# Reset and update gate of a GRU step summed and passed through the sigmoid separately

### Which function is being tuned?

```python
gi = x @ W_ih + b_ih
gh = h @ W_hh + b_hh
i_r, i_z, i_n = jnp.split(gi, 3, axis=-1)
h_r, h_z, h_n = jnp.split(gh, 3, axis=-1)
r = jax.nn.sigmoid(i_r + h_r)
z = jax.nn.sigmoid(i_z + h_z)
n = jnp.tanh(i_n + r * h_n)
h_new = (1.0 - z) * n + z * h
```

### Which lines change?

The sum over the parts of both gates, one instruction before, becomes two of half the size: that of the reset gate where it stood, that of the update gate behind the transposition of the candidate's product. The sigmoid, one instruction 32 wide before, becomes two 16 wide, each released by its own sum. The scan that makes `na` waits for the reset gate's sigmoid alone; the two small VectorE instructions behind it, which read the update gate, wait for the second sigmoid.

```diff
-        r_new, z_new, n_new = rz[:, :, GROUP - 1:GROUP], rz[:, K * B:, GROUP - 1:GROUP], na[:, :, GROUP - 1:GROUP]
+        r_new, z_new, n_new = rz[:, 0:K * B, GROUP - 1:GROUP], rz[:, K * B:, GROUP - 1:GROUP], na[:, :, GROUP - 1:GROUP]
             def gru_rz(t):
-                act.wait_ge(S["rz_pre"], t + 1)
-                run(r_new.rearrange("p a o -> p (a o)"), pre[:, :, :].rearrange("p m b -> p (m b)"),
-                    ACT.Sigmoid, scale=1 / PS).then_inc(S["rz_done"], 1)
+                act.wait_ge(S["r_pre"], t + 1)
+                run(r_new.rearrange("p a o -> p (a o)"), pre[:, 0:K].rearrange("p m b -> p (m b)"),
+                    ACT.Sigmoid, scale=1 / PS).then_inc(S["r_done"], 1)
+                act.wait_ge(S["z_pre"], t + 1)
+                run(z_new.rearrange("p a o -> p (a o)"), pre[:, K:].rearrange("p m b -> p (m b)"),
+                    ACT.Sigmoid, scale=1 / PS).then_inc(S["z_done"], 1)
...
                 dve.wait_ge(S["now_in"], t + 1)
-                V.tensor_reduce(pre[:, :, :], terms, AX, ALU.add).then_inc(S["rz_pre"], 1)
+                V.tensor_reduce(pre[:, 0:K], terms[:, 0:K], AX, ALU.add).then_inc(S["r_pre"], 1)
                 dve.wait_ge(S["gates_mm"], t * 2 + 2)
                 link(V.transpose(rows_n, bank_g[1][:, 0:P].rearrange("p (g q s) -> p g q s", q=4, s=2)))
-                dve.wait_ge(S["rz_done"], t + 1)
+                V.tensor_reduce(pre[:, K:], terms[:, K:], AX, ALU.add).then_inc(S["z_pre"], 1)
+                dve.wait_ge(S["r_done"], t + 1)
                 V.tensor_tensor_scan(pairs["na"], pairs["r"], pairs["seq_n"], 0.0, ALU.mult, ALU.add
                                      ).then_inc(S["n_pre"], 1)
-
+                dve.wait_ge(S["z_done"], t + 1)
                 tt_(seq_h[:, :, 1:2], z_new, hh[:, :, 1:2], ALU.mult)
                 link(ts_(omz[:, :, 1:2], z_new, -AS, AS, ALU.mult, ALU.add))
                 dve.wait_ge(S["n_done"], t + 1)
```

More of the change, by code:

```diff
@@ L355, in adaln_ffn_kernel @@
             setup_dve zero_set const_set warm wih_hi whh_hi b2_hi b1_mm b1_hi l0_hi wih_split whh_split b1_split b2_split l0_split moe_lo moe_hi
-            bias_zero bi_sum bi_ready bias_hi bias_row h_hi h_new h_ready gates_mm now_in rz_pre n_pre rz_done n_done gru_chain h_kept
+            bias_zero bi_sum bi_ready bias_hi bias_row h_hi h_new h_ready gates_mm now_in r_pre z_pre n_pre r_done z_done n_done gru_chain h_kept
             x_hi x_split gi_mm gi_done grid_chain grid_a grid_r grid_hi
```

### What did one profiled run look like?

One profiled execution on the slowest core, in us unless ns is written; L12 is line 12 of the kernel. 1 busy time (PEld: TensorE's weight loads), 2 busy tenths in 40 slices (PEclk: granted clock), 3 DMA queues, 4 the chain that ended last, 5 costly groups with the idle time before them and its releaser, 6 DMA issues.

```text
span 1902.0 us, 95597 instructions
## 1 busy us (share of the span) xinstructions
PE 1730.2 (91%) x41062; PEld 1165.8 (61%) x41062; DVE 1298.2 (68%) x5787; ACT 779.6 (41%) x2713; POOL 299.5 (16%) x599
## 2 busy tenths in 40 slices
PE   6888888878889999989799999989799999988998
PEld 5777677666566666656566666655566666654444
DVE  6888788887667777767677777767567677753323
ACT  5655566543234444432233434332234343422443
POOL 2222222221211111121211111121211111121001
PEclk8999999999999999999999999999999999999999
DMA  7435444455326677425336676435246666349994
GB/s 257 143 145 194 172 168 168 153 186 143 123 86 192 202 214 213 142 85 158 114 96 203 189 226 202 142 80 168 81 124 201 198 197 197 114 116 348 376 361 147
DMA packets 176689, 334.06 MB, mean 176 GB/s; under 512 B 46448, under 2 KB 46600, under 8 KB 176264
## 3 DMA queue, kind: packets, MB, share of 16 engines
q1 hardware_dynamic: 171144, 311.17, 51.4%
q0 software_dynamic: 5120, 16.78, 2.7%
HBM read 263.10 MB, written 64.78 MB: 172 GB/s over the span
## 4 chain that ended last, share of the span: by engine, by line
PE 68%; DVE 16%; ACT 6%; issue 5%; SPq 3%; DMA 1%; another core or an unknown queue 1%; DVEq 0%; POOL 0%; ACTq 0%
PE bank_g L675 15%; PE bank L903 15%; PE bank_g L680 12%; PE bank_g L691 9%; PE bank L923 7%; DVE xt L1360 5%; DVE na L1366 3%; DVE pre L1362 3%; ACT rz L1041 3%; DVE hs_early L1372 3%; ACT seq_h L1041 3%; PE bank L717 2%; PE bank L899 1%; PE bank_l L909 1%; PE bank L885 1%
## 5 line engine op out<-in xcount | busy, mean ns | idle before, releaser
L1750 POOL COPY hxs<-hs 128x32 f16<-128x32 f16 x512 | 223.7, 437 | 1377.5 <-DVE hs L1380 1377.5
L1041 ACT ACTIVATE rz<-pre 128x32 f32<-128x32 f32 x512 | 126.0, 246 | 741.4 <-DVE pre L1362 736.2
L675 PE MATMUL bank_g<-whh,hs_early 128*32 128x256 f16 x8192 | 319.8, 276 | 119.5 <-DVE hs_early L1372 118.6
L1360 DVE STREAM_TRANSPOSE xt<-bank_g 128x256 f32<-128x256 f32 x512 | 231.1, 451 | 216.5 <-PE bank_g L680 199.5
L675 PEld LDWEIGHTS bank_g<-whh,hs_early 128*32 128x32 f16 x8192 | 171.9, 96 | 315.7 <-DVE hs_early L1372 309.2
L691 PE MATMUL bank_g<-whh,hs 128*32 128x128 f16 x16384 | 328.6, 220 | 13.2 <-issue 13.1
L903 PE MATMUL bank<-wm,wih 128*128 128x512 f16 x1272 | 310.7, 382 | 5.3 <-issue 4.0
L680 PE MATMUL bank_g<-whh,hs 128*32 128x256 f16 x8192 | 314.5, 274 | 0.1
L691 PEld LDWEIGHTS bank_g<-whh,hs 128*32 128x32 f16 x16384 | 259.9, 97 | 19.3 <-issue 17.1
L680 PEld LDWEIGHTS bank_g<-whh,hs 128*32 128x32 f16 x8192 | 204.4, 96 | 23.0 <-DVE hs L1380 3.4
L1041 ACT ACTIVATE seq_h<-na 128x16 f32<-128x16 f32 x512 | 114.8, 224 | 231.3 <-DVE na L1366 231.3
(11 more groups left out here) (234 smaller groups left out, 2064.1 us busy)
## 6 DMA issues: line engine op xcount, KB each, us to landing
wm<-moe_split SPq DMA_DIRECT2D x318, 512.0 KB, 4.6
wm<-in_w_moe SPq DMA_DIRECT2D x32, 768.0 KB, 5.4
moe_split<-wm SPq DMA_DIRECT2D x32, 768.0 KB, 5.1
wih<-x_rows SPq DMA_DIRECT2D x58, 256.0 KB, 4.7
y_rows<-wih SPq DMA_DIRECT2D x58, 256.0 KB, 4.7
whh<-moe_split SPq DMA_DIRECT2D x24, 512.0 KB
gi<-moe_split SPq DMA_DIRECT2D x18, 512.0 KB, 6.7
xr<-in_x SPq DMA_DIRECT2D x16, 512.0 KB, 4.4
```

Source lines behind the costliest of these rows:

```text
L675: mm(out_strip(0, j, 2 * P), early_cols[:, 8 * B * k:8 * B * (k + 1)], strip(whh[:, 1, k, 0:2 * D], j), start=(k == 0), stop=False)
L1041: return nc.scalar.activation(dst, src, func, **kw)
L1360: link(V.transpose(rows, bank_g[0][:, 0:2 * P].rearrange("p (m c) -> p m c", c=32)))
L1750: Q.tensor_copy(hxs[:, par, :, :, :, col].rearrange("p s k b -> p s (k b)"), hs_new).then_inc(S["h_kept"], 1)
```

### How fast was the old version?

| | before |
|---|---|
| median of 3 runs | 1906.26 us |
| profiled execution, its own time | 1903.8 us |
| its span in the profile | 1902.0 us |
| TensorE matmul busy | 1730.2 us (91%) |
| VectorE busy | 1298.2 us (68%) |
| ScalarE busy | 779.6 us (41%) |
| granted TensorE clock | 0.991 of full speed |
| chain that ended last: TensorE, VectorE, ScalarE | 68%, 16%, 6% |

### What did the forecast say?

The GRU loop, closed by hs_early, was taken as the bound, with TensorE waiting in 208 of 512 steps. 208 x 0.06 = 12 us plus 4 us for the others made 1906 + 16 = 1922 us, range 1907 to 1940.

### Faster or slower?

The edit hardly moved the run time (+0.30%).

The changed kernel takes 1909.83 us (median of 40 runs) where the kernel before takes 1903.54 us (median of 41 runs). One of the 40 took 8554.94 us and is no part of the comparison; without it the median is 1909.80. The ratio is 1.0030, 95% interval 1.0025 to 1.0036: slower by about 6 us. The forecast was slower by 16 us, 1922 for 1906 us, with 1907 to 1940 as its range. The measured time lies inside that range and the way was right, but the change is less than half as large as forecast. Of the 12 us between 1922 and 1910, 2.7 lie in the base: the median of 3 runs from which the forecast started was 1906.26 us.

What follows compares the result with a forecast made beforehand.

Steps and rivals of the forecast that it cites:

- the update gate's spare time: In the step shown, omz is ready at 1001.45 and hs_early starts at 1001.65: 0.20 us to spare before the change.
- the forecast delay of 0.06 us: In the GRU loop, omz ends near 1001.67, so hs_early begins at 1001.71 instead of 1001.65.
- strongest way to the other side: Update gate's trip shorter by 0.1 us: tanh sets hs_early again, 0.03 us gained in 208 steps, 1900 us; faster 0.07.
- 0.35 us, read off the tanh: From a VectorE instruction's end over a 16-wide activation back to VectorE (1001.30 to 1001.65), putting z at 1001.44.
- the link: Handover from the end of omz to the start of hs_early, taken as 0.04 us.
- The reset gate's lead: After the half-size sum, the scan na starts at 1001.01 instead of 1001.04: 0.03 us sooner.
- the 208 steps: Of 512 GRU steps, those where TensorE waits for hs_early, 118.6 us in all; each pays 0.06 us, together 12 us.
- the other 304: Steps where TensorE's matmuls of other layers fill the loop: 0.01 to 0.02 us each, an estimate, together 4 us.

Runs made afterwards that it cites:

- the three kernels that beat it: Changed kernel, but update gate of the step before: 0.9926; second sum ahead of the transposition: 0.9923; one sum, two sigmoids: 0.9959 of the kernel before.

### Why the prediction came out as it did

The kernel became slower by 6 us (1909.83 for 1903.54 us) because the update gate, whose value had 0.2 us to spare before, now sets the state in nearly every step. Its sum stands behind the transposition of the candidate's product, so its sigmoid ends at 1.417 us after the step's first transposition starts. The two small VectorE instructions that read it (seq_h, the gate times the old state, and omz, one minus the gate) end at 1.711, and the scan that closes the loop (hs_early) starts at 1.745 instead of 1.736. With the same instructions, but VectorE reading the update gate of the step before (which gives another result), the scan started at 1.683 and the kernel took 0.9926 of the time before; with the second sum moved ahead of that transposition it took 0.9923. So the split itself is a gain, and the late update gate eats it and 0.3% more.

**The way, and the mechanism.** The prediction said that the reset gate's path would get shorter, the update gate's spare time would be more than spent, and hs_early would come later. That is what happened. But the way was right by a narrow margin, and in part by luck: the forecast delay of 0.06 us was too large by 0.05, and what remained was 0.009. The prediction's strongest way to the other side was an update gate that is quicker by 0.1 us. Its trip was in fact quicker by 0.06, and 0.01 to 0.02 us more off the path through omz would have turned the sign.

**The step that failed: 0.06 us for each step.** Measured, it is 0.009 us in the median step and 0.012 in the mean. It was a difference of two numbers near 1.7 us, each with small errors, and nearly all of them went one way:

- From the end of the second sum back to VectorE the prediction took 0.35 us, read off the tanh. It took 0.29: 0.034 to the start of the sigmoid, 0.224 for the sigmoid, and then 0.033 from its end to the start of seq_h, where a scan starts 0.101 behind the end of its activation. That is 0.06 too much. In return omz started 0.09 behind seq_h and not 0.06. Together with a sum that ended 0.01 sooner, and 0.034 for the link and not 0.04, omz ended 0.04 and hs_early started 0.045 us sooner than forecast (1.745 for 1.79).
- The start of hs_early before was read from one step, at 1.73; the median is 1.736. These 0.006 us are two thirds of the whole effect.

The reset gate's lead was no part of this difference. The prediction had it at 0.03 us; the scan that makes the candidate's argument (na) in fact starts 0.042 and ends 0.052 sooner (1.324 for 1.376), but the tanh that it hastens then lies finished for 0.163 us until hs_early starts, for 0.101 before.

**The other step that failed: who pays.** The prediction let the 208 steps pay in which the matmul stands as idle, and took 0.01 to 0.02 us for the other 304, since TensorE's other matmuls would cover part. The trace of the kernel before showed otherwise already: TensorE starts 0.055 us behind the end of hs_early in the median step and less than 0.06 behind it in 476 of 511, and the weight load of these matmuls waited for hs_early in 503 steps. The matmuls ahead are shown as running past that start, but they don't set it. Matched one by one, the changed kernel's steps are longer in 87% of the cases in which TensorE had stood idle, by 0.010 us in the median, and in 85% of the others, by 0.009: both groups pay alike. And when the second sum was put later still, so that hs_early came 0.239 us later, the steps took 114 us longer, as if 477 of the 512 paid in full. So the sum was 512 x 0.009 = 5 us, of 6 measured in the loop, where the prediction had 208 x 0.06 + 4 = 16. The two errors went against each other: 0.06 us in all 512 steps would have made 31 us.

The Trainium skill, Perfetto Trace Analysis, section "Per-instruction lifecycle: what the profiler-reported window actually captures", says that the profiler works out a matmul's end from the instruction's size and doesn't observe it. By that statement, an absent gap at TensorE is no evidence of slack, and the trace agrees: the matmuls of the other layers were shown until 1004.93 us while the next ones began at 1004.90, and 281 steps without a gap in the changed kernel paid for a later state.

**What the added instructions cost.** Less than the split gains. VectorE has 86 us more to do and ScalarE 73, and the kernel that kept all of them, with the second sum ahead of the transposition, was faster than the kernel before. The second sum does hold up the scan na: that scan starts 0.131 us behind the end of the first sigmoid in the changed kernel and 0.102 where the sum stands behind the scan. In the changed kernel these 0.03 us fall on the tanh, which is early anyway. A sum over half of the data took 0.203 us for 0.253, and its follower started 0.12 us behind its start for 0.17: the 48 elements fewer save 0.05 us, or 1.04 ns each, and by an estimate from these two sizes 0.07 us of the slot don't depend on the size. The Trainium skill, Perfetto Trace Analysis, section "Optimizing Scalar/DVE Operations", gives some 60 ns of such a fixed cost for VectorE on SBUF, of which the profiled duration shows about twice as much. The slot agrees within 0.01 us; the fixed part of the duration, worked out the same way, is 0.153 us here, more than the page's 0.12, but 0.127 where the same sum stood behind the scan na and waited for nothing (0.177 us in all).

**What limits the gain.** TensorE is close behind. With the scan at 1.683 us, 0.062 sooner than in the changed kernel, the step became only 0.036 us shorter in the median, and TensorE's start fell from 0.055 to 0.079 us behind hs_early. The steps without idle time at TensorE held it back: there it started 0.084 us behind hs_early, and they became 0.032 us shorter; the steps with idle time, at 0.056, took the whole 0.062. The loop of the GRU and TensorE's list of matmuls are nearly equal, so a later state is paid nearly in full and an earlier one in part. That the matmuls which fill the step hold TensorE there is read from this split of the steps; a kernel with fewer of them wasn't tried.

### What carries over to other kernels?

When an instruction is split so that one half may go first, follow the half left behind to where the two meet again, and price both paths from the medians of all steps: here a gain of 0.053 us was on the table, and the place of the second half turned it into a loss of 0.009. In a loop between engines look at how long the consumer starts behind its producer's end, step by step; if that is the bare handover (0.055 us here) in nearly all steps, the path is critical in nearly all of them, however busy the consumer seems. Move the half that can wait to a place where its result is still in time, not to the last one in which nobody asks for it yet.

### What did the runs show of the hardware?

The handover from ScalarE to VectorE looked unlike for two kinds of instruction. A scan started 0.101 us behind the end of its activation: hs_early behind the tanh in the kernel before and in the three kernels that beat it, and na behind the sigmoid in the kernel before. A tensor_tensor started 0.033 behind the sigmoid's end in the changed kernel and in the one with the latest sum. So it isn't the function, sigmoid or tanh, that makes the difference.

An instruction of VectorE was also recorded as lasting longer right behind a wait: the tensor_tensor 0.176 us for the 0.151 that it takes without one, and a sum over 48 elements 0.203 for 0.177 behind the scan and 0.193 directly behind the other sum. Whether the tensor_tensor starts sooner or is only recorded so is open. In sum it was done 0.21 us behind the sigmoid, and the next instruction started 0.09 us behind its start for the usual 0.07.
